# The h, q and k prologue of a two-layer graph kernel, made block by block beside the first row's steps

## What was changed

The prologue's block goes away. Iterations s = -7 to 15 carry both the making of h, q and k and, from s = 0, the steps of row 0. h is still made eight tiles at a time, in every second iteration up to s = 8; q and k are made four tiles at a time, for block j in fixed distances ahead of step j (product five iterations ahead, squares four, scaling three, transposes two, copies one). The linear product of h and turned h share bank 5, h_t has one buffer, the stacks' transposes use bank 3, and so the fourth score tile of a row 0 step goes to bank 0 once the product of the first tile has read it. The copy of the q and k products to SBUF is dropped; the scaling reads PSUM. The low half's subtraction moves from VectorE to GpSimd.

```diff
@@ -20,6 +20,8 @@
 RING = 10
 CH = 8
 NCH = NT // CH
+START = 7
 FULL = 32768.0
 EPS = 1e-5
...
@@ -141,288 +143,6 @@
             sp.dma_start(ring[:, slot(n), :, :].rearrange("p t i -> p (t i)"), adj_sq[i * NB + j])\
                 .then_inc(slot_landed[slot(n)], 16)
 
-        with ExitStack() as pro:
...
+        xt = nb_t[0:D + 1, :, :].rearrange("p b i -> p (b i)")
+        w_sb = w_lin[0:D + 1, 0:D]
+        wqk_sb = w_lin[0:D + 1, D:3 * D]
+        ht = x1[0:D + 1, 0:CH * P]
+        sqh = x1[:, 2 * S:3 * S].rearrange("p (t d) -> p t d", d=D)
+        sqqk = x1[:, 3 * S:4 * S].rearrange("p (t d) -> p t d", d=D)
+        qk32 = [x1[:, (4 + i) * S:(5 + i) * S].rearrange("p (t c d) -> p t c d", c=2, d=D) for i in range(2)]
+        parts16 = [x1[:, (6 + i) * S:(7 + i) * S].bitcast(F16).rearrange("p (t c e d) -> p t c e d", c=2, e=2, d=D)
+                   for i in range(2)]
+        smalls = relu_sum[:, :, :].rearrange("p k t -> p (k t)")
+        sigh, th, vh, uh, fh = (smalls[:, i * CH:(i + 1) * CH] for i in range(5))
+        sigqk, tqk, vqk, uqk, fqk, gqk, e2, c2, c2s = (
+            smalls[:, (5 + i) * CH:(6 + i) * CH].rearrange("p (t c) -> p t c", c=2) for i in range(9))
+        lin_h = bank[5][:, :].rearrange("p (t d) -> p t d", d=D)
+        hT = bank[5]
+        lin_qk = [bank[6 + i][:, :].rearrange("p (t c d) -> p t c d", c=2, d=D) for i in range(2)]
+        stacks = bank[3][:, :].bitcast(F16)
+        st_q, st_k = stacks[:, 0:S], stacks[:, S:2 * S]
+        def score_bank(s, t):
+            return sc[0] if s < NB and t == T - 1 else sc[t]
+
         z_rows = h
...
-                    for o in (0, D):
-                        pe.matmul(sc[t][o:o + D, :], kst[:, c + o:c + o + D], q1[:, i * S:(i + 1) * S],
-                                  start=True, stop=False)
-                    for o in (0, D):
-                        mm = pe.matmul(sc[t][o:o + D, :], kst[:, c + o:c + o + D], q2[:, i % 2, :],
-                                       start=False, stop=True)
-                    mm.then_inc(scores_ready[t], 1)
+                    if s == NB and t == 0:
+                        pe.wait_ge(prod_ready[T - 1], s)
+                    score(s, t)
+            def score(s, t):
+                i, j = row_of(s), column_of(s)
+                c = j * S + t * P
+                to = score_bank(s, t)
+                for o in (0, D):
+                    pe.matmul(to[o:o + D, :], kst[:, c + o:c + o + D], q1[:, i * S:(i + 1) * S],
+                              start=True, stop=False)
+                for o in (0, D):
+                    mm = pe.matmul(to[o:o + D, :], kst[:, c + o:c + o + D], q2[:, i % 2, :],
+                                   start=False, stop=True)
+                mm.then_inc(scores_ready[t], 1)
+            def linear_h(n):
+                if n == 1:
+                    pe.wait_ge(m["x_loaded"], 16)
+                if n >= 1:
+                    pe.wait_ge(m["h_rows_ready"], n)
+                for t in range(CH):
+                    c = (n * CH + t) * P
+                    mm = pe.matmul(lin_h[:, t, :], xt[:, c:c + P], w_sb, start=True, stop=True)
+                mm.then_inc(m["lin_h_ready"], 1)
+            def turn_h(n):
+                pe.wait_ge(m["h_ready"], n + 1)
+                for i in range(CH // 2):
+                    t = n * CH + 2 * i
+                    mm = pe.transpose(hT[:, i * P:(i + 1) * P],
+                                      h[:, t:t + 2, :].rearrange("p t d -> p (t d)"), ident[:, :])
+                mm.then_inc(m["h_t_ready"], 1)
+            def linear_qk(j):
+                pe.wait_ge(m["h_rows_ready"], j // 2 + 1)
+                if j >= 2:
+                    pe.wait_ge(m["qk_ready"], j - 1)
+                for t in range(T):
+                    c = (j % 2 * T + t) * P
+                    mm = pe.matmul(bank[6 + j % 2][:, t * P:(t + 1) * P], ht[:, c:c + P], wqk_sb,
+                                   start=True, stop=True)
+                mm.then_inc(m["lin_qk_ready"], 1)
+            def turn_qk(j):
+                pe.wait_ge(m["hi_ready"], j + 1)
+                pe.wait_ge(m["lo_ready"], j + 1)
+                if j >= 1:
+                    pe.wait_ge(m["stacks_a"], j)
+                for t in range(T):
+                    for c, st in enumerate((st_q, st_k)):
+                        mm = pe.transpose(st[:, t * P:(t + 1) * P], parts16[j % 2][:, t, c, :, :]
+                                          .rearrange("p c d -> p (c d)"), ident16[:, :])
+                mm.then_inc(m["stack_t_ready"], 1)
 
             def support(s):
                 i, j, k = row_of(s), column_of(s), s % NB
@@ -608,12 +408,35 @@
                                    start=True, stop=True)
                 mm.then_inc(m["z_ready"], 1)
 
-            for s in range(STEPS):
-                scores(s)
+            pe.wait_ge(m["loaded"], 16 * 4)
+            pe.wait_ge(m["ones_ready"], 5)
+            for s in range(-START, NB):
+                if s >= 0:
+                    pe.wait_ge(m["stacks_a"], s + 1)
+                    if s == 0:
+                        pe.wait_ge(m["q2_ready"], 1)
+                    for t in range(T - 1):
+                        if s >= 1:
+                            pe.wait_ge(prod_ready[(T - 1, 1, 2)[t]], s)
+                        score(s, t)
                 if s >= 1:
                     support(s - 1)
-                    if is_lower(s - 1):
-                        neighbours(s - 1)
+                if s >= 0:
+                    pe.wait_ge(prod_ready[0], s + 1)
+                    score(s, T - 1)
+                if 0 <= s + 2 < NB:
+                    turn_qk(s + 2)
+                if 0 <= s + 5 < NB:
+                    linear_qk(s + 5)
+                if s % 2 == 1 and (s + START) // 2 < NCH:
+                    linear_h((s + START) // 2)
+                if s % 2 == 0 and (s + START - 1) // 2 < NCH:
+                    turn_h((s + START - 1) // 2)
+            for s in range(NB, STEPS):
+                scores(s)
...
-            for s in range(STEPS):
+            def attention(s):
                 for t in range(T):
                     act.wait_ge(scores_ready[t], s + 1)
-                    act.activation(sc[t][:, :], sc[t][:, :], ACT.Sigmoid, bias=cst[:, 6:7],
+                    of = score_bank(s, t)
+                    act.activation(of[:, :], of[:, :], ACT.Sigmoid, bias=cst[:, 6:7],
                                    scale=cst[:, 5:6]).then_inc(att_ready[t], 1)
+            def square_h(n):
+                act.wait_ge(m["lin_h_ready"], n + 1)
+                if n >= 1:
+                    act.wait_ge(m["ratio_h_ready"], n)
+                act.activation(sigh, lin_h[:, :, 0], ACT.Sigmoid)
+                act.activation(sqh, lin_h, ACT.Square).then_inc(m["sig_h_ready"], 1)
+            def rows_h(n):
+                act.wait_ge(m["h_t_ready"], n + 1)
+                for b in range(2):
+                    dst = ht[0:D, :].rearrange("d (i b c) -> d i b c", b=2, c=P)[:, :, b, :]
+                    mm = act.activation(dst, hT[b * D:(b + 1) * D, :].rearrange("d (i c) -> d i c", c=P), ACT.Copy)
+                mm.then_inc(m["h_rows_ready"], 1)
+            def square_qk(j):
+                act.wait_ge(m["lin_qk_ready"], j + 1)
+                if j >= 1:
+                    act.wait_ge(m["ratio_qk_ready"], j)
+                act.activation(sigqk, lin_qk[j % 2][:, :, :, 0], ACT.Sigmoid)
+                act.activation(sqqk, bank[6 + j % 2][:, :].rearrange("p (t d) -> p t d", d=D), ACT.Square)\
+                    .then_inc(m["sig_qk_ready"], 1)
+            def high(j):
+                act.wait_ge(m["qk_ready"], j + 1)
+                if j >= 2:
+                    act.wait_ge(m["stack_t_ready"], j - 1)
+                act.activation(parts16[j % 2][:, :, :, 0, :], qk32[j % 2], ACT.Copy).then_inc(m["hi_ready"], 1)
+            def stack(j):
+                act.wait_ge(m["stack_t_ready"], j + 1)
+                o = slice(j * S, (j + 1) * S)
+                act.activation(kst[:, o], st_k, ACT.Copy)
+                act.activation(q1[:, o], st_q, ACT.Copy).then_inc(m["stacks_a"], 1)
+            act.wait_ge(m["loaded"], 16 * 4)
+            act.activation(ex[:, 0:3], sc_in[:, ES:ESK + 1], ACT.Exp).then_inc(m["exps_ready"], 1)
+            for s in range(-START, NB):
+                if s % 2 == 1 and 0 <= (s + START - 2) // 2 < NCH:
+                    rows_h((s + START - 2) // 2)
+                if 0 <= s + 1 < NB:
+                    stack(s + 1)
+                if s % 2 == 0 and (s + START - 1) // 2 < NCH:
+                    square_h((s + START - 1) // 2)
+                if 0 <= s + 4 < NB:
+                    square_qk(s + 4)
...
-            def product(s):
+            def product(s, tiles=range(T)):
                 n = PLACE["step", s]
                 if s >= 2:
                     dve.wait_ge(m["support_done"], s - 1)
```

(187 more changed lines are left out.)

249 lines of the change are left out of this document (removed).

## The computation

```python
N, D = 8192, 64                       # x: (8192, 64), adj: (8192, 8192), entries 0 or 1
def lorentz_linear(x, W, b, scale):
    h = x @ W.T + b
    time = sigmoid(h[:, :1]) * exp(scale) + 1.1
    xn = h[:, 1:]
    sq = clip(sum(xn * xn, -1, keepdims=True), 1e-8)
    return concatenate([time, xn * sqrt((time * time - 1.0) / sq)], -1)

# layer 0
h = lorentz_linear(x, W, b, scale)
q = lorentz_linear(h, Wq, bq, scale_q)
k = lorentz_linear(h, Wk, bk, scale_k)
qm = concatenate([-q[:, :1], q[:, 1:]], -1)
att = adj * sigmoid((2.0 + 2.0 * (qm @ k.T)) / att_scale + att_bias)
support = att @ h
inner = -support[:, :1] ** 2 + sum(support[:, 1:] ** 2, -1, keepdims=True)
x = layernorm(x + support / sqrt(clip(abs(-inner), 1e-8)))
# layer 1
deg = clip(sum(adj, 1, keepdims=True) + 1.0, 1.0)
z = concatenate([x, (adj @ x + x) / deg], 1) @ W1 + b1
out = relu(z)
x = layernorm(x + out / maximum(norm(out, 1), 1e-12))
```

## The kernel as it stood

| what | before |
|---|---|
| median of 3 runs | 1510.72 us |
| the profiled execution's own time | 1512.5 us |
| its span | 1510.7 us |
| TensorE busy | 1455.9 us, 96% |
| VectorE busy | 882.6 us, 58% |
| ScalarE busy | 849.1 us, 56% |
| GpSimd busy | 291.4 us, 19% |
| chain that ended last, share of TensorE | 89% |

### Its profile

How to read it: one execution, slowest core, us unless ns; L and a number is a source line. 1 busy time by engine, 2 the same in 40 slices (tenths; PEclk the granted TensorE clock), 3 DMA queues, 4 the chain that set the end, 5 groups by cost and what they waited for, 6 DMA issues and landing times.

```text
span 1510.7 us, 23658 instructions
## 1 busy us (share of the span) xinstructions
PE 1455.9 (96%) x9056; PEld 638.0 (42%) x9056; DVE 882.6 (58%) x1568; ACT 849.1 (56%) x1530; POOL 291.4 (19%) x657
## 2 busy tenths in 40 slices
PE   5969999999999999999999999999999999999994
PEld 5944444444444444444443434333333333333342
DVE  3757777676666656555564645545455454545377
ACT  3668777676665656555554545445444344434267
POOL 3530203022030303020020302003021030030257
PEclk9659999999999999999999999999999999999997
DMA  9008879697787868687776878678777777777881
GB/s 310 39 12 307 295 262 334 270 315 286 278 318 268 323 241 354 244 340 264 306 284 263 348 271 348 248 280 321 296 308 279 271 311 286 309 293 291 322 360 43
DMA packets 61769, 419.15 MB, mean 277 GB/s; under 512 B 7061, under 2 KB 11350, under 8 KB 11415
## 3 DMA queue, kind: packets, MB, share of 16 engines
q1 hardware_dynamic: 61656, 417.64, 72.5%
HBM read 415.52 MB, written 2.10 MB: 276 GB/s over the span
## 4 chain that ended last, share of the span: by engine, by line
PE 89%; DVE 3%; ACT 0%; issue 0%; POOLq 0%; POOL 0%
PE bank L546 29%; PE bank L533 15%; PE bank L536 15%; PE bank L571 14%; PE bank L558 14%; PE bank L580 1%; DVE h L771 1%; PE bank L594 1%; DVE neighbour_t L745 0%; PE bank L588 0%; DVE q_row_swapped L780 0%; DVE x_of_row L781 0%; DVE product L787 0%; DVE k_stack L779 0%; ACT k_stack L691 0%
## 5 line engine op out<-in xcount | busy, mean ns | idle before, releaser
L698 ACT ACTIVATE bank<-bank,score_constants 128x512 f32<-128x512 f32 x1024 | 706.6, 749 | 550.4 <-PE bank L536 549.9
L735 DVE TENSOR_TENSOR product<-bank,adjacency_ring 128x512 f32<-128x512 f32 x1024 | 665.2, 689 | 288.0 <-ACT bank L698 287.2
L546 PE MATMUL bank<-product,h 128*64 128x512 f32 x2048 | 482.2, 592 | 0.0
L533 PE MATMUL bank<-q_stack,k_stack 128*64 128x512 f16 x2048 | 394.8, 381 | 2.6 <-PEq L182 2.6
L536 PE MATMUL bank<-q_row_swapped,k_stack 128*64 128x512 f16 x2048 | 394.0, 380 | 0.0
L745 DVE TENSOR_TENSOR neighbour_t<-bank,neighbour_t 128x512 f32<-128x512 f32 x136 | 94.0, 691 | 284.3 <-PE bank L571 284.3
L571 PE MATMUL bank<-adjacency_ring,one_and_x 128*64 128x512 f32 x1088 | 255.1, 593 | 0.0
L546 PEld LDWEIGHTS bank<-product,h 128*64 128x64 f32 x2048 | 144.6, 137 | 193.0 <-issue 148.0
L558 PE MATMUL bank<-adjacency_ring,one_and_x 128*64 128x512 f32 x960 | 225.9, 592 | 0.0
L845 POOL TENSOR_TENSOR work_a<-support_nat 128x256 f32<-128x256 f32 x16 | 9.8, 614 | 1052.7 <-ACT support_nat L658 1052.7
L536 PEld LDWEIGHTS bank<-q_row_swapped,k_stack 128*64 128x64 f16 x2048 | 117.5, 110 | 144.7 <-issue 67.1
(11 more groups left out here) (118 smaller groups left out, 660.6 us busy)
## 6 DMA issues: line engine op xcount, KB each, us to landing
adjacency_ring<-adj_sq SPq DMA_DIRECT2D x392, 1024.0 KB, 6.9
x_of_row<-x_nat SPq DMA_DIRECT2D x16, 128.0 KB, 4.5
x<-product SPq DMA_DIRECT2D x16, 128.0 KB, 1.7
neighbour_t<-x_t SPq DMA_DIRECT2D x1, 1820.0 KB
neighbour_t<-x_t SPq DMA_DIRECT2D x1, 260.0 KB
w_rows_sb<-w_rows SPq DMA_DIRECT2D x1, 193.0 KB, 13.6
wqk_sb<-wqk_t SPq DMA_DIRECT2D x1, 32.5 KB
w_sb<-w_t SPq DMA_DIRECT2D x1, 16.2 KB
```

Source lines behind the costliest of these rows:

```text
L533: pe.matmul(sc[t][o:o + D, :], kst[:, c + o:c + o + D], q1[:, i * S:(i + 1) * S], start=True, stop=False)
L546: mm = pe.matmul(acc_sup[o:o + D, :], h[:, j * T + t, :], prod[s % 2][:, t, :], start=k == 0 and t < 2, stop=k == NB - 1 and t >= 2)
L698: act.activation(sc[t][:, :], sc[t][:, :], ACT.Sigmoid, bias=cst[:, 6:7], scale=cst[:, 5:6]).then_inc(att_ready[t], 1)
L735: dve.tensor_tensor(prod[s % 2][:, t, :], sc[t][:, :], ring[:, slot(n), t, :], ALU.mult)\
```

## On the chip

The edit cost 1.4% of the run time.

The change made the kernel slower: 1532.09 us median of four runs (1531.59 to 1533.41) against 1511.44 us before, 1.0138 times as long (95% interval 1.0126 to 1.0151).

The account below looks back on a forecast made before the run. Making h, a loop through all engines, bounds row 0: step 0 at 50 us, five pairs to about 150, two steps of 6 us, four of 4.5; row 1 near 180 instead of 161.4, +20 us, 1530 us, range 1514 to 1548.

Parts of the forecast that it names:

- the start of row 1: End of row 0: TensorE is full from there on, so the time moves with it; near 180 us instead of 161.4.
- The first scores of row 0: Start of row 0's step 0, no longer behind a prologue to 105.5 us: expected at 50 us.
- The pair of steps with h: Two row 0 steps with one h block made beside them: 19 to 22 us, five such pairs to about 150 us.
- the links of the loop: From one scaled h to the next through all engines, transpose 1.1 us to scaling of h 0.8: 19 to 22 us.
- The rival: Row 0 pairs cost only VectorE's 13.5 us, row 1 starts near 150 us: 1500 us; faster by over 0.2%: chance 0.13.
- The steps after: Row 0's last six steps, after the five pairs: two of 6 us, four of 4.5 us held by bank 0 used twice.

## Looking back

### Why the prediction was right

**Main cause.** The kernel is slower because row 0, which TensorE filled at 3.44 us a step, is now a chain of waits between the engines. Five times a block of h has to go round through TensorE, ScalarE, VectorE and GpSimd, in queues that also hold a step's sigmoids and products, and the rounds that lie wholly beside steps took 18.2 to 19.1 us for two steps while the busiest engine worked 14.4 to 16.0 us. In the kernel before, the same work in series took less: 9.4 us for a prologue round of eight tiles (h blocks scaled at 53.81 and, three rounds later, at 82.11 us, with TensorE busy all the time at a granted clock of 0.50), and 6.9 us for two steps, 16.3 us. Swapping two pieces of VectorE's work, with every engine's work the same, took a pair to 17.0 us and the kernel from 1532.1 to 1526.2 us. Leaving four of the h blocks out took a pair to 13.1 us and the kernel to 1510.9 us.

Of the 71.5 us by which row 0 grew, 47 lie in the four whole pairs beside h (74.5 us for eight steps that took 27.5), 15 in the last six steps (35.7 us instead of 20.7), which no h block holds up, and the rest in the two steps between. Against them stand the 50.6 us by which row 0 starts earlier.

**What bounds the kernel, and where the time moves.** The prediction said that the time moves by as much as the start of row 1. It held: row 1's first scores went from 161.37 to 182.28 us, and 1349.3 us followed in both kernels.

**The first scores of row 0.** Forecast at 50 us, measured at 54.9, against 105.5 before. Ending the prologue early did win 50.6 us.

**The pair of steps with h.** Forecast at 19 to 22 us by adding up the links of the loop, measured at 18.2 to 19.1. The links as written add up to 19.2 to 20.6 us; nothing written down covers the rest up to 22. The 20.6 gives TensorE's product of h 3.4 us; it took 1.9 us at 107.64 us. One link was another than written: in three of the four pairs the chain goes from the first products to the q and k product by VectorE's scaling of q and k, not by the fourth score, though in the pair from 100 to 118 us TensorE waited only 0.17 us for it. The rival, that VectorE's work alone sets a pair, was near in its size (13.5 us forecast, 12.4 measured) and wrong as a bound.

**The steps after.** Forecast: step 10 (counted from 0) at 150 us, then two steps of 6 us and four of 4.5 us to 180. Measured between first products: step 10 starts at 148.2 us, and the six steps took 6.6, 5.0, 6.5, 7.0, 5.3 and 5.3 us, 35.7 us to 183.8; row 1's first scores stand 1.5 us ahead of its first products. The 4.5 us were too low. Using bank 0 twice makes a loop of two scores, two sigmoids and two products, 5.21 us by itself when only this was put into the kernel before (1539.3 us); and the first two of the four steps took 6.5 and 7.0 us, the one with the last q and k still to be scaled, the other with TensorE's clock lowered.

**Luck in the number.** Row 1 started 2.3 us later than forecast, but this is the sum of larger errors: row 0 started 4.9 us late, its first ten steps took 6.7 us less than forecast, the last six 5.7 us more, and 1.5 us go off for scores ahead of products. The forecast's own numbers, 180 less 161.4 us, give 18.6, which it rounded up to 20; 20.9 was measured. The loop was foreseen; that the time came within 2.1 us is partly luck.

**TensorE's clock took part,** and the prediction had it at most in the product of h (2.0 to 3.4 us). Of the four pairs those at a granted clock of 0.89 and 0.90 took 18.3 and 18.2 us, those at 0.84 and 0.83 took 19.0 and 19.1 us. In one step behind the h blocks, 7.0 us long, the granted clock was 0.81 on average, between its levels of 1.2 and 2.4 GHz: TensorE had waited 1.45 us before its scores, and support products that take 1.9 us elsewhere took 3.2. With the two pieces of VectorE's work swapped the same step, after the same wait of 1.45 us, kept a clock of 1.00 and took 5.3 us, and with only bank 0 used twice TensorE waited 1.57 us in every step at a clock of 1.00; so the wait ahead of it does not explain the fall. The Trainium skill, "TensorE: Matmul & The Clock Gate", Part 1, says that the throttled state is the default and that activity releases it. The traces agree only in part: between 53.98 and 82.28 us of the prologue before, TensorE was busy 28.25 of 28.30 us and the granted clock stayed at 0.50. TensorE's timeline of the kernel after, in the step of 7.0 us:

```profile
164.71 0.41 PE L294 MATMUL bank<-q_stack,k_stack 128*64 128x512 f16 x2 [1.45 <-DVE product L611]
...
166.42 3.19 PE L346 MATMUL bank<-product,h 128*64 128x512 f32 x8
```

**What stays open.** How the 5.5 us that an h block costs a pair divide among the queue order on ScalarE, the one on TensorE, the shared bank 5 and the lowered clock was not tried; no run changed the clock alone. Nor is it settled what the second use of bank 0 costs within these pairs: with row 0's support products left out and their bank given to the fourth score tile the kernel took 1532.7 us, but the granted clock had fallen too, from between 0.83 and 0.90 to between 0.58 and 0.79. The runs show that the order of the queues, and not the total work of an engine, holds the pair.

### What to carry to other kernels

Before two stages are laid over each other, add up the longest round from one block to the next through all queues, not only each engine's work: two stages in series at 9.4 and 6.9 us became one of 18.6 us with no engine above 16. Count a shared buffer as a link of that round: one PSUM bank used twice a step took 3.44 us to 5.21 in steps that TensorE had filled. When the round is what binds, look at the order within a queue: here it was worth 5.9 us, while moving work to an idle engine had cost 2.3 us at most.

### What was not expected of the hardware

- With row 0's support products left out, and the fourth score tile in their bank, the granted clock in the pairs was between 0.58 and 0.79 instead of between 0.83 and 0.90, and the kernel took 1532.7 us, no less than the 1532.1 us with all of the work.
- VectorE's 128x8 multiply of two SBUF tiles took 0.16 us alone and 0.92 us while GpSimd's subtraction was running (kernel after):

```profile
113.44 1.15 POOL L863 TENSOR_TENSOR one_and_x<-one_and_x 128x512 f16<-128x512 f32 x1
113.70 0.92 DVE L678 TENSOR_TENSOR one_and_x<-relu_sums 128x8 f32<-128x8 f32 x1
```

  The Trainium skill, "GPSIMD Engine Reference", Specifications, says that GpSimd's SBUF interfaces are shared with VectorE and contended by VectorE instructions with two SBUF inputs. The trace agrees: the multiply ended at 114.62 us, just behind the subtraction at 114.59, and the one ahead of it, which reads a bank and overlapped the subtraction from 113.44 to 113.78 us, kept its 0.68 us.
